# Cross-attention and a mixture of experts on one core: the second norm's low half moved to VectorE, the gate in three rounded passes, the last batch in one piece

### What does this kernel compute?

```python
# x: (4, 512, 128), ctx: (4, 77, 96), mask: (4, 77); 2 heads of 64; 8 experts, 2 chosen
ln = layernorm(x) * ln_l_g + ln_l_b              # after a plain layernorm of x
q  = ln @ Wq.T
kv = concat([layernorm_affine(ctx) @ Wkv.T, ln @ Wlkv.T], axis=1)
qn, kn = rmsnorm(q) * SCALE, rmsnorm(k)          # per head
attn = softmax(where(mask, qn @ kn.T, -max))
x  = x + (attn @ v) @ Wo.T + bo
l2 = layernorm(x)                                # the second norm
gates = softmax(l2 @ Wg + bg)
top, idx = top_k(gates, 2)
x  = x + sum(top * (l2 @ W[idx] + b[idx]))
```

### What was edited?

`l2T`, the whole copy, is gone. ScalarE makes `l2H` alone, and VectorE makes `l2L` by subtracting `l2H` from the transpose in PSUM (before: GpSimd, from the two copies in SBUF). The gate takes three passes over `l2H`, `l2L` and a split `Wg`, and `split` makes that. REAR has four whole batches. The orders of all four engines are new, with 26 unread transposes in place of 60 (14, 1, 4, 4 and 3). In `logits` the subtract reads the gate's PSUM, and the two best values are moved by a maximum over one element in place of a copy.

```diff
-REAR = ((0, 0, 4), (1, 0, 4), (2, 0, 4), (3, 0, 2), (3, 2, 4))
+REAR = ((0, 0, 4), (1, 0, 4), (2, 0, 4), (3, 0, 4))
 TENSOR = """
-    warm 0 35 7   weights 0 0 0   warm 1 3 7   weights2 0 0 1   warm 2 11 7   xT 0 0 2   warm 3 11 7   q 0 0 3
-    v 0 0 4   xT 1 0 5   k 0 0 6   ctxT 0 0 7   v 1 0 0   q 1 0 1   ssk 0 0 2   ctx_v 0 0 4   qT 0 0 5   k 1 0 7
+    warm 0 14 7   weights 0 0 0   warm 1 1 7   weights2 0 0 1   warm 2 4 7   xT 0 0 2   warm 3 4 7   k 0 0 3
+    q 0 0 4   v 0 0 5   xT 1 0 6   ssk 0 0 7   ctxT 0 0 0   q 1 0 1   k 1 0 2   ctx_v 0 0 3   v 1 0 6   ssk 1 0 0
...
 VECTOR = """
-    logits 2 0   high 1 1   top 2 0   logits 3 0   logits 4 0   top 3 0   high 2 0   top 4 0   high 2 1
-    high 3 0   high 4 0
+    esum2 3 0   high 0 0   x2 3 0   stats2 3 0   high 0 1   l2L 2 0   logits 2 0   high 1 0   top 2 0   l2L 3 0
+    high 1 1   logits 3 0   top 3 0   high 2 0   high 2 1   high 3 0   high 3 1
...
-            "l2T": lambda p, n: (l2T_made, p + 1),
-            "gate": lambda p, n: (lg_made, p + 1),
+            "l2T": lambda p, n: (l2L_made, p + 1),
+            "gate": lambda p, n: (lgs_made, p + 1),
...
-            def l2L_(p, n):          # GpSimd
-                pool.tensor_tensor(l2L[:, b % 2, a * P:e * P], l2T[:, b % 2, a * P:e * P],
-                                   l2H[:, b % 2, a * P:e * P].bitcast(F32), ALU.subtract).then_inc(l2L_made, 1)
...
-                for dst in (l2T, l2H):
-                    last = act.copy(dst[:, b % 2, a * P:e * P], bank("l2T", p, 0)[:, 0:(e - a) * P])
-                last.then_inc(l2T_made, 1)
+                act.copy(l2H[:, b % 2, a * P:e * P], bank("l2T", p, 0)[:, 0:(e - a) * P]).then_inc(l2H_made, 1)
...
+            def l2L_(p, n):          # VectorE
+                dve.tensor_tensor(l2L[:, b % 2, a * P:e * P], bank("l2T", p, 0)[:, 0:(e - a) * P],
+                                  l2H[:, b % 2, a * P:e * P].bitcast(F32), ALU.subtract).then_inc(l2L_made, 1)
...
-                dve.tensor_copy(lg[:, s, 0:E], bank("gate", p, 0)[:, 0:g * E].rearrange("p (t e) -> p t e",
-                                                                                       e=E)).then_inc(lg_made, 1)
+                logits = bank("gate", p, 0)[:, 0:g * E].rearrange("p (t e) -> p t e", e=E)
+                dve.wait_ge(dve_step, step(dve.tensor_copy(lg[:, s, 0:E], logits)))
...
-                dve.wait_ge(dve_step, step(dve.tensor_copy(two[:, s, 0:2], top[:, s, 0:2])))
+                dve.wait_ge(dve_step, step(dve.tensor_reduce(two[:, s, 0:2], top[:, s, 0:2].unsqueeze(3), AX.X, ALU.max)))
...
-                    last = pe.matmul(bank("gate", p, 0)[:, (t - a) * E:(t - a + 1) * E], l2T[:, b % 2, t * P:(t + 1) * P],
-                                     Wg0[:], start=True, stop=True)
+                    c = slice(t * P, (t + 1) * P)
+                    last = three(bank("gate", p, 0)[:, (t - a) * E:(t - a + 1) * E], l2H[:, b % 2, c], l2L[:, b % 2, c],
+                                 WgH[:], WgL[:])
```

More of the change, by code:

```diff
@@ new lines @@
+    warm 0 14 7   weights 0 0 0   warm 1 1 7   weights2 0 0 1   warm 2 4 7   xT 0 0 2   warm 3 4 7   k 0 0 3
+    q 0 0 4   v 0 0 5   xT 1 0 6   ssk 0 0 7   ctxT 0 0 0   q 1 0 1   k 1 0 2   ctx_v 0 0 3   v 1 0 6   ssk 1 0 0
+    qT 0 0 7   ctx_k 0 0 5   warm 4 3 4   qT 1 0 4   ctx_ss 0 0 6   score 0 0 32   score 0 1 17   xT 2 0 5
+    maskT 0 0 4   score 0 2 60   score 0 3 23   score 0 4 45   q 2 0 1   v 2 0 7   value 0 0 0   value 0 1 -
+    value 0 2 -   value 0 3 -   xT 3 0 6   qT 2 0 2   k 2 0 3   q 3 0 1   v 3 0 4   k 3 0 5   ssk 2 0 6
@@ new lines @@
+    xT 4 0 3   value 0 4 -   ssk 3 0 6   score 1 0 57   score 1 1 24   score 1 2 06   k 4 0 3   q 4 0 5
+    qT 3 0 7   score 1 3 12   den 0 0 4   score 1 4 06   denT 0 0 4   value 1 0 7   value 1 1 -   value 1 2 -
+    proj 0 0 31   score 2 0 25   score 2 1 06   value 1 3 -   value 1 4 -   score 2 2 25   score 2 3 13
+    proj 1 0 40   score 2 4 67   den 1 0 2   qT 4 0 5   denT 1 0 1   ssk 4 0 3   v 4 0 2   value 2 0 6
+    value 2 1 -   l2T 0 0 7   value 2 2 -   value 2 3 -   value 2 4 -   gate 0 0 0   den 2 0 1   l2T 1 0 4
@@ new lines @@
+    denT 2 0 3   score 3 0 27   proj 2 0 56   score 3 1 10   gate 1 0 4   score 3 2 27   score 3 3 01
+    score 3 4 35   value 3 0 6   value 3 1 -   value 3 2 -   value 3 3 -   value 3 4 -   high 0 0 2   high 0 1 7
+    proj 3 0 40   den 3 0 1   high 0 2 3   denT 3 0 5   low 0 0 6   low 0 1 1   l2T 2 0 2   high 0 3 7
+    low 0 2 6   low 0 3 0   low 1 0 4   low 1 1 5   low 1 2 1   low 1 3 6   high 1 0 0   gate 2 0 3   high 1 1 7
+    high 1 2 2   l2T 3 0 4   high 1 3 5   low 2 0 3   low 2 1 1   low 2 2 0   low 2 3 7   gate 3 0 6   low 3 0 4
@@ L47 @@
+    low 3 1 3   low 3 2 1   low 3 3 2   high 2 0 5   high 2 1 0   high 2 2 7   high 2 3 6   high 3 0 4
+    high 3 1 0   high 3 2 5   high 3 3 3
 """
 VECTOR = """
[L49 to L52, removed]
@@ L53 @@
-    x2 0 0   esum1 1 0   stats2 0 0   esum2 1 0   kL 4 0   esum1 2 0   msk 4 0   esum2 2 0   QL 4 0   logits 0 0
-    x2 1 0   stats2 1 0   esum1 3 0   x2 2 0   top 0 0   esum2 3 0   stats2 2 0   high 0 0   esum1 4 0
-    esum2 4 0   x2 3 0   logits 1 0   stats2 3 0   top 1 0   x2 4 0   stats2 4 0   high 0 1   high 1 0
-    logits 2 0   high 1 1   top 2 0   logits 3 0   logits 4 0   top 3 0   high 2 0   top 4 0   high 2 1
-    high 3 0   high 4 0
+    consts 0 0   stats1 0 0   stats1 1 0   ctx_stats 0 0   gain 0 0   ctx_apply 0 0   kL 0 0   ssq 0 0
@@ new lines @@
+    shift 0 0   msk 0 0   ssq 1 0   qn 0 0   stats1 2 0   kL 1 0   qn 1 0   QL 0 0   ctx_kL 0 0   QL 1 0
+    ctx_ms 0 0   msk 1 0   mask 0 0   stats1 3 0   stats1 4 0   cbias 0 0   ssq 2 0   split 0 0   qn 2 0   kL 2 0
+    ssq 3 0   msk 2 0   kL 3 0   QL 2 0   esum1 0 0   msk 3 0   esum2 0 0   qn 3 0   QL 3 0   ssq 4 0   kL 4 0
+    qn 4 0   x2 0 0   esum1 1 0   esum2 1 0   stats2 0 0   x2 1 0   msk 4 0   stats2 1 0   esum1 2 0   l2L 0 0
+    esum2 2 0   QL 4 0   logits 0 0   l2L 1 0   x2 2 0   logits 1 0   top 0 0   stats2 2 0   top 1 0   esum1 3 0
@@ L58 @@
+    esum2 3 0   high 0 0   x2 3 0   stats2 3 0   high 0 1   l2L 2 0   logits 2 0   high 1 0   top 2 0   l2L 3 0
+    high 1 1   logits 3 0   top 3 0   high 2 0   high 2 1   high 3 0   high 3 1
 """
 SCALAR = """
-    weights 0 0   apply1 0 0   weights2 0 0   lnT 0 0   apply1 1 0   qsq 0 0   v 0 0   lnT 1 0   k 0 0   ctxT 0 0
-    qsq 1 0   v 1 0   ctx_v 0 0   QH 0 0   k 1 0   ctx_k 0 0   QH 1 0   apply1 2 0   exp 0 0   lnT 2 0   exp 0 1
-    exp 0 2   qsq 2 0   apply1 3 0   v 2 0   exp 0 3   lnT 3 0   exp 0 4   k 2 0   QH 2 0   k 3 0   apply1 4 0
@@ L63 @@
[L63 to L67, removed]
@@ L68 @@
-    apply2 4 0   low 1 2   l2T 3 0   gexp 2 0   low 1 3   l2T 4 0   low 2 0   low 2 1   gexp 3 0   low 2 2
-    low 2 3   gexp 4 0   low 3 0   low 3 1   low 4 0   low 4 1
+    weights 0 0   apply1 0 0   weights2 0 0   lnT 0 0   apply1 1 0   k 0 0   qsq 0 0   lnT 1 0   ctxT 0 0
+    qsq 1 0   v 0 0   k 1 0   v 1 0   ctx_v 0 0   QH 0 0   ctx_k 0 0   QH 1 0   apply1 2 0   exp 0 0   lnT 2 0
+    exp 0 1   exp 0 2   qsq 2 0   exp 0 3   apply1 3 0   exp 0 4   lnT 3 0   apply1 4 0   k 2 0   qsq 3 0   k 3 0
@@ new lines @@
+    QH 2 0   v 2 0   v 3 0   oT 0 0   lnT 4 0   exp 1 0   exp 1 1   exp 1 2   QH 3 0   dens 0 0   qsq 4 0   k 4 0
+    exp 1 3   exp 1 4   exp 2 0   exp 2 1   oT 1 0   exp 2 2   exp 2 3   dens 1 0   exp 2 4   QH 4 0   apply2 0 0
+    v 4 0   l2H 0 0   apply2 1 0   oT 2 0   dens 2 0   l2H 1 0   exp 3 0   exp 3 1   gexp 0 0   exp 3 2   exp 3 3
+    exp 3 4   gexp 1 0   oT 3 0   apply2 2 0   dens 3 0   low 0 0   low 0 1   low 0 2   l2H 2 0   low 0 3
+    low 1 0   apply2 3 0   low 1 1   low 1 2   gexp 2 0   l2H 3 0   low 1 3   low 2 0   low 2 1   low 2 2
@@ L70 @@
+    low 2 3   gexp 3 0   low 3 0   low 3 1   low 3 2   low 3 3
 """
 GPSIMD = """
[L72 to L75, removed]
@@ L76 @@
-    pair 0 0   rstd2 3 0   res 0 0   pair 0 1   rstd2 4 0   res 0 1   l2L 2 0   pair 1 0   l2L 3 0   res 1 0
-    pair 1 1   l2L 4 0   res 1 1   pair 2 0   pair 2 1   res 2 0   pair 3 0   res 2 1   pair 4 0   res 3 0
-    res 4 0
+    blanks 0 0   ident 0 0   rstd1 0 0   rstd1 1 0   ctx_rstd 0 0   rq 0 0   rk 0 0   rq 1 0   rstd1 2 0
+    xbo 0 0   ctx_rk 0 0   rk 1 0   rstd1 3 0   shifted 0 0   rq 2 0   rstd1 4 0   e01 0 0   xbo 1 0   e23 0 0
+    rk 2 0   rq 3 0   rk 3 0   e01 1 0   rq 4 0   e23 1 0   xbo 2 0   e01 2 0   rstd2 0 0   e23 2 0   xbo 3 0
@@ L79 @@
+    rstd2 1 0   rk 4 0   e01 3 0   e23 3 0   rstd2 2 0   pair 0 0   rstd2 3 0   res 0 0   pair 0 1   res 0 1
+    pair 1 0   res 1 0   pair 1 1   pair 2 0   res 1 1   pair 2 1   res 2 0   pair 3 0   res 2 1   pair 3 1
+    res 3 0   res 3 1
 """
@@ L152, in build @@
         Wg_end = sb("Wg_end", [P, E])
+        WgH = sb("WgH", [P, E], F32R)
+        WgL = sb("WgL", [P, E], F32R)
         We0 = sb("We0", [P, E, C])
@@ L165, in build @@
         shift = sb("shift", [P, 1])
-        mbias = sb("mbias", [M, B])
```

(63 more changed lines are left out.)

### What does the profiler show before the change?

The page is one execution under the profiler, slowest core; times in us unless marked ns, Lnnn a source line. Parts: engine busy times, 40 slices in busy tenths (PEclk is TensorE's granted clock), DMA queues, the critical chain, the costliest instruction groups (busy, mean ns, idle before and its releaser), DMA issues.

```text
span 118.6 us, 2507 instructions
## 1 busy us (share of the span) xinstructions
PE 105.5 (89%) x733; PEld 74.5 (63%) x733; DVE 79.4 (67%) x317; ACT 85.9 (72%) x209; POOL 92.3 (78%) x113
## 2 busy tenths in 40 slices
PE   4999988999999989999999989999999999797500
PEld 4999877673487654654284577677578867485300
DVE  0541599302287572597209559999999999999990
ACT  0327878789898995799685799695969593597600
POOL 3570479999999999959986659949169899879982
PEclk9999998699999999999999999999999999999995
DMA  3616951000000000000000000000000110110112
GB/s 101 149 15 182 343 102 34 0 0 3 0 0 0 7 0 0 6 3 0 0 0 0 0 6 0 0 8 3 0 0 12 37 44 6 38 47 0 44 44 88
DMA packets 6679, 3.92 MB, mean 33 GB/s; under 512 B 2314, under 2 KB 6282, under 8 KB 6667
## 3 DMA queue, kind: packets, MB, share of 16 engines
q1 hardware_dynamic: 5835, 3.41, 10.4%
q10 hardware_dynamic: 832, 0.36, 1.1%
HBM read 2.72 MB, written 1.05 MB: 32 GB/s over the span
## 4 chain that ended last, share of the span: by engine, by line
POOL 38%; PE 27%; DVE 18%; issue 11%; ACT 3%; POOLq 1%; DVEq 0%; ACTq 0%
PE PS L923 8%; DVE part L892 6%; PE PS L1068 6%; POOL esum L421 5%; PE PS L1047 5%; POOL rq L396 4%; POOL e L430 4%; POOL xbo L442 4%; POOL rk L402 3%; POOL rstd L388 3%; PE PS L1102 2%; DVE acc L892 2%; POOL pair L473 2%; POOL rstd L450 2%; POOL We L378 2%
## 5 line engine op out<-in xcount | busy, mean ns | idle before, releaser
L602 ACT ACTIVATE probs<-PS,shift,rk 128x512 f32<-128x512 f32 (+1 forms) x40 | 25.0, 694 | 4.6 <-PE PS L1047 4.4
L660 ACT ACTIVATE scaled<-PS,w 128x128 f32<-128x128 f32 x64 | 17.4, 385 | 4.6 <-PE PS L916 3.7
L1068 PE MATMUL PS<-probs,V_sb 128*64 128x512 f32 (+1 forms) x80 | 16.1, 519 | 0.0
L914 PE MATMUL PS<-WeH,l2H 128*128 128x512 f32 x32 | 13.5, 423 | 1.8 <-ACT scaled L660 0.9
L473 POOL TENSOR_TENSOR pair<-scaled 128x512 f32<-128x512 f32 x8 | 10.3, 1286 | 4.0 <-ACT scaled L660 3.6
L916 PE MATMUL PS<-WeH,l2L 128*128 128x512 f32 x32 | 12.6, 393 | 0.0
L915 PE MATMUL PS<-WeL,l2H 128*128 128x512 f32 x32 | 12.5, 391 | 0.0
L430 POOL TENSOR_TENSOR e<-probs,probs 128x1024 f32<-128x1024 f32 (+1 forms) x5 | 9.7, 1931 | 3.0 <-ACT probs L602 3.0
L421 POOL TENSOR_TENSOR esum<-probs,probs 128x1024 f32<-128x1024 f32 (+1 forms) x5 | 10.7, 2141 | 1.1 <-ACT probs L602 1.1
L923 PE MATMUL PS<-ident 128*128 128x128 f32 x60 | 9.4, 324 | 1.5 <-POOL ident L366 1.5
L1047 PE MATMUL PS<-QH,KH 64*128 64x512 f32 (+1 forms) x40 | 9.0, 435 | 1.3 <-DVE QL L773 0.7
(11 more groups left out here) (144 smaller groups left out, 280.8 us busy)
## 6 DMA issues: line engine op xcount, KB each, us to landing
out_dram<-x SPq DMA_DIRECT2D x8, 128.0 KB, 1.7
x_sb<-in_x_dram SPq DMA_DIRECT2D x3, 256.0 KB, 5.5
We_sb<-in_L_ffn_W_dram SPq DMA_DIRECT2D x1, 512.0 KB, 5.3
We_end<-in_L_ffn_W_dram SPq DMA_DIRECT2D x1, 512.0 KB, 8.9
x_sb<-in_x_dram SPq DMA_DIRECT2D x2, 128.0 KB, 2.5
Wlkv_sb<-in_L_xattn_Wlkv_dram ACTq DMA_DIRECT2D x1, 128.0 KB, 3.0
ctx_sb<-in_ctx_dram SPq DMA_DIRECT2D x1, 115.5 KB
Wkv_sb<-in_L_xattn_Wkv_dram ACTq DMA_DIRECT2D x1, 96.0 KB, 2.8
```

Source lines behind the costliest of these rows:

```text
L602: act.activation(probs[p % 2][n][:, h, s], ps[:, s], ACT.Exp, bias=shift[:, 0:1], scale=rk[:, b, n, h:h + 1]).then_inc(probs_made, 1)
L660: last = act.activation(scaled[m // 2 % 2][:, m % 2, e], ps[:, e], ACT.Copy, scale=w[:, m, e:e + 1])
L914: pe.matmul(dst, lH, rH, start=True, stop=False)
L1068: last = pe.matmul(bank("value", p, 0)[h * D:(h + 1) * D, s], v, pr, start=(n == 0), stop=(n == KT - 1))
```

### What were the times without the change?

| what | value |
|---|---|
| median of three runs | 121.44 us (121.33 to 122.02) |
| profiled execution: its own time, its span | 120.44 us, 118.6 us |
| mean granted TensorE clock | 0.971 |
| busy: TensorE, VectorE, ScalarE, GpSimd | 105.5, 79.4, 85.9, 92.3 us |
| VectorE busy in 72:80, 80:88, 88:96, 96:104, 104:112 | 7.76, 7.72, 7.68, 7.70, 7.75 us |
| GpSimd busy in 16:32, 32:48 and 48:64 | 15.38, 15.44, 13.09 us |
| chain that ended last, by engine | GpSimd 38%, TensorE 27%, VectorE 18%, issue 11%, ScalarE 3% |
| subtract for Q's low half on VectorE, 128x512 from PSUM (line 773, in the chain) | 0.75 us |

### Did it help?

Run time went down by 4.7%.

The kernel takes 115.95 us (median, 115.82 to 117.75) against 121.56 us: ratio 0.953, 95% interval 0.949 to 0.957, so 5.6 us less. The profiled execution's span is 113.9 us, 4.7 us less. A kernel's executions fall into a faster and a slower state: ratios and their intervals come from the faster ones alone, medians and ranges from all.

What follows compares the result with a forecast made beforehand. Unread transposes bound the start, then GpSimd (16 to 60 us), and VectorE the rear; 1.5 to 2 us in front, roughly even to 1 us in the rear and 0.5 us sum to 3 us less: 118.4 us, range 115.2 to 121.8.

Steps and rivals of the forecast that it cites:

- the front: Start of the kernel: fewer unread transposes let ScalarE's first batch start about 2.5 us sooner; 1.5 to 2 us gained.
- GpSimd's full stretch: GpSimd, full from 16 to 60 us, takes over as the limit, so some of the start's 2.5 us is lost.
- strongest rival: First two batches' projections: TensorE stays at 1.2 GHz, about 4 us more, VectorE's tail 1 us; about 123 us; slower 0.18.
- the slow pace: Start, at the weight transposes: with less work in front, TensorE may still be at 1.2 GHz, losing some gain.
- VectorE's sum decides, roughly even: Rear: VectorE, busy 7.7 of every 8 us, decides; added subtracts and savings roughly even, at best 1 us gained.
- The low half: Between transposes and expert matmuls: GpSimd loses 1.27 us a batch, ScalarE 0.57; matmuls about 1 us sooner, 0.5 us counted.
- The subtract itself: Rear: VectorE takes over four subtracts from PSUM at 0.75 us each, about 3 us more.
- the gate's three passes: Gate on TensorE: three passes cost under 1 us a batch, mostly hidden.
- The last batch in one piece: Rear: VectorE loses the second small round of gating for the last batch, about 1.5 us.
- VectorE beside GpSimd: Rear: the 1.31 us copy and 1.18 us multiply get shorter or find GpSimd free more often; about 2 us saved.

### Why was the prediction right, and where its sum was off?

**The main cause: fewer unread transposes.** The prediction gave the front 1.5 to 2 us, arguing that ScalarE waits for weight transposes queued behind 35 unread ones, but that some of the gain would be lost to a slow TensorE and to a GpSimd that is full from 16 us on. The mechanism was right and the size too small. With 23 unread transposes in place of 60 and nothing else changed, the old kernel took 118.36 us, 0.972 (0.965 to 0.980) of what it took before that edit; with the 60 put back into the new one it took 3% more, and the first and the last residual (the sum of a batch's input and its attention) came 3.3 us later alike. This is about 3.4 of the 5.6 us (2.5 to 4.3 by the interval). The mis-sized step was to count GpSimd's full stretch as a limit that would take over: GpSimd is full there because its chain of rq, rk and rstd (the factors of the norms) starts when q has been projected, so an earlier start moves the whole chain, at 10.5 us in place of 12.7 in the new kernel and at 10.0 with the short run alone. In the new order all of it reached the end; in the old one a single trace kept 3.0 us up to 40 us and 1.7 us at the end, so some loss there was right to expect.

**TensorE's clock, the other way it could have ended.** The prediction's strongest rival was a TensorE at 1.2 GHz through the first projections, 4 us lost. It did not come there: the first piece's q, four matmuls, takes 0.61 us after as before, starting at 8.79 us in place of 11.14, and the granted clock is 1.00 from 16 to 24 us, where q and v of the second batch are projected. Before, then after:

```profile
11.14 0.61 PE L964 MATMUL PS<-WT,lnT 128*128 128x128 f32 x4
```

```profile
8.79 0.61 PE L956 MATMUL PS<-WT,lnT 128*128 128x128 f32 x4
```

Ahead of that the slow pace did come, as the prediction feared, and was cheap: the last two weight transposes take 0.63 us after and 0.38 before. A stretch at 0.50 comes a little later, at 20 to 22 us, in the kernel before and not in the new one.

**The rear: "VectorE's sum decides, roughly even".** VectorE's busy time is indeed even (79.4 and 79.1 us), but the step from there to "no gain" failed twice. First, the sum does not decide alone: with 5.4 us of its expert work left out, by which VectorE's busy time fell by 3.3 us, the old kernel gained only 1.5 us. Second, an even sum says nothing of when the work is done. The new order brings batch 1's residual from 69 to 56 us, so that VectorE does 29.0 us of work in the 36 us ahead of the expert stage where it did 21.8 us in 33, and the stage shrinks from 36.5 to 30.7 us. Some of this is paid before the stage begins: the new order enters it at 79.9 us, the old one with the short run of transposes at 77.4. All parts but the short run of transposes together gave a ratio of 0.983 (0.974 to 0.992), 2.1 us (1.0 to 3.2), where the prediction had 0.5 to 1.5. So the rear gained at least what was counted, by a way that the sum had left out, and the total came within its range near the lower end, which owes something to that range being 6.6 us wide.

**The low half: counted as 0.5 us, and worth more in the new order.** With both copies on ScalarE, the subtract on GpSimd and a one-pass gate put back, at the better of two places for GpSimd's first subtract, the new kernel took 119.57 us, ratio 0.986 in place of 0.953. Most of that is a wait and a slow clock: a step of GpSimd in batch 1's norm took 1.16 us beside an add of VectorE, in place of 0.19, batch 1's transposes came 0.8 us later, TensorE was idle for 2.39 us where it had been idle for 0.82, its granted clock fell to 0.50 until nearly 72 us, and batch 2's residual came 2.6 us later. The sum of the prediction had no term for either. By this trace the wait is the luck of the order more than the price of the work: in the new kernel the subtract, which stands on VectorE at that place, holds the add back until GpSimd's step is done. Why the clock fell stays open. The subtract itself was sized rightly, 0.68 us each against 0.75, and so were the gate's three passes: 0.4 us a batch more, where the prediction said under 1.

**The last batch in one piece** was counted as 1.5 us of VectorE gained. In the old order alone it took 3.6 us off VectorE's busy time (79.4 to 75.8) and yet cost 1.1%: the expert stage got 3.5 us shorter and began 3.9 us later, since batch 2's residual waited for the whole last batch's softmax sums. It pays, if at all, only with the new order; how the 2.1 us divide between order, whole batch and low half stays open, since whole batch and low half were each measured in one order only.

**VectorE beside GpSimd.** The prediction counted about 2 us for a copy and a multiply that were long beside GpSimd. The copy that took up to 1.31 us became a maximum over one element and takes 0.15 us each time, 0.6 us in all in place of 2.0; the multiply that took up to 1.18 us still takes up to 0.92, 2.7 us in all as before, as it kept its form. Not counted was the subtract in `logits`, which now reads PSUM: 0.19 us each time where it took up to 1.31, 0.8 us in all in place of 2.4. One stretch of after shows the pattern, in its timeline:

```profile
59.95 1.29 POOL L437 TENSOR_TENSOR xbo<-x_sb,bo_b 128x512 f32<-128x512 f32 x1
60.10 2.21 DVE L786 TENSOR_TENSOR esum<-esum,e 128x1024 f32<-128x1024 f32 x1
...
61.19 1.21 POOL L443 TENSOR_SCALAR nmean<-mv 128x4 f32<-128x4 f32 x1
```

The same add takes 1.23 us at 35.55 us and 2.21 us here, where it starts beside GpSimd's, and GpSimd's tiny step behind it 1.21 us in place of 0.23. The Trainium skill, "SBUF — State Buffer", section "SBUF: two separate sides", says that GpSimd and a VectorE instruction in a two-port mode, or one with two SBUF inputs beside a GpSimd instruction that reads SBUF, hold a shared pair of ports one at a time, for the whole instruction; this trace agrees, with the numbers above. By that rule the low half's subtract, one of whose inputs is in PSUM, has nothing to wait for there, and the trace agrees: 677 to 691 ns in all four, the last of them beside an addition of GpSimd from start to end:

```profile
95.86 1.28 POOL L458 TENSOR_TENSOR pair<-scaled 128x512 f32<-128x512 f32 x1
95.87 0.68 DVE L835 TENSOR_TENSOR l2L<-PS,l2H 128x512 fp32r<-128x512 f32 x1
```

### What carries over to other kernels?

Work that nobody reads is paid in full where the first real work queues behind it, and a full engine downstream does not absorb the delay if its own chain starts there: look at what lets the full engine begin. A sum of busy time tells whether an engine can be the limit, not whether it is, and it holds the engine's waits for its neighbour; and when several parts were tuned together, putting one back measures its place in that order, not its own price: one step that met an add of VectorE cost 1 us, and 2.6 us by the next residual. Look at TensorE's granted clock wherever a kernel comes out slower than its order explains: at half of it 16 projections took 1.91 us in place of 1.06.

### What did the runs show of the hardware?

TensorE's pace at the start does not show in the granted clock. Before, in two stretches of 2 us full of unread transposes:

```profile
4.00:6.00 2.00, 2.00 (x11) 2.00 (x10) 0.82 (x6) 0.00 (x0) 1.68 (x6) 1.00 0.43 85
6.00:8.00 2.00, 2.00 (x21) 2.00 (x20) 0.94 (x8) 0.00 (x0) 1.71 (x4) 1.00 0.09 4
```

The clock reads 1.00 in both, and yet 11 instructions fit in the first and 21 in the second; the pace of single instructions is the better witness there. In the middle of the kernel reading and pace agree: 0.50, and 1.91 us for what takes 1.06 us at 1.00.

An idle gap alone does not tell whether the clock falls. With the low half put back it fell 0.7 us into a gap, and with batch 1's second norm late in a gap of 0.96 us that ends at 65.36 us; in the new kernel it read 1.00 through a gap of 1.47 us that ends at 28.88 us; and in the kernel before it read 0.50 from 20 to 22 us, though TensorE had been idle for no more than 0.39 us at a time in the 4 us ahead.
